# Taking the zero padding out of a 48-row matmul in an FP4 feed-forward kernel

## The chip, the cores and the metric

The kernel runs on one core of one Trainium2 chip. The metric is the device time of one execution in microseconds (us); before the change it is 612.85 us, the median of three runs (611.16 to 613.03).

## The reference

The input x has 4 sequences of 2048 tokens with 256 features. The first half of the layer is a linear state-space model with 16 states, the second a feed-forward block whose weights and activations are quantized to FP4 in blocks of 16:

```python
xB = einsum('bsh,nh->bsn', x, B); xD = einsum('bsh,oh->bso', x, D)
state_t = state_(t-1) @ A.T + xB_t                       # 16 states, over 2048 tokens
out = einsum('bsn,hn->bsh', states, C) + xD              # [tokens,16] x [16,256] + [tokens,256] x [256,256]
x1 = layernorm(x + layernorm(out) * gamma + beta)
h = silu(fp4(x1) @ fp4(w_gate).T) * (fp4(x1) @ fp4(w_up).T)   # 256 -> 704
result = layernorm(x1 + fp4(h) @ fp4(w_down).T)               # 704 -> 256
```

What concerns us is one term of `out`: the 16 states of each token times the matrix C.

## The kernel before

All products that need float32 accuracy are made of float32r matmuls: each operand is split into a high part (rounded to float32r) and a low part (the rest), and hi\*hi + hi\*lo + lo\*hi are added up in PSUM. A matmul here has three sizes: its contraction, which lies on the partitions of both operands (the rows of TensorE's array), the columns of the operand that is loaded into the array first (LDWEIGHTS, the engine PEld in the profile), and the columns that are streamed through it (MATMUL, the engine PE).

**Staging.** A first stage (0 to about 72 us) loads and transposes x into `xT`, quantizes and transposes the weights, and computes the states of all tokens by chunks of 8 (`chunk_states`, and the chain of small matmuls `link`, L959 to L979, whose operands have only the 16 state rows as contraction). The states end up in `statesHi` and `statesLo`, with eight positions of a chunk on 8 x 16 partitions. Then 64 tiles of 128 tokens go through the layer. `run` (L261) writes the order out by hand: every engine has a list of (operation, lag), and in step i it does the operation for tile i - lag. Steps 0 to 15 are written out, the rest is a loop of 8 steps a turn.

**One step of TensorE** is the list in L1075: six transposes of h (`h_turn`, L1062), twelve matmuls of the up projection (`gu1`, `gu2`), two transposes of x1 (`x_turn`, L1030), the seven matmuls of `layer`, eighteen of `ffn_down`, six of `gu0`. That is 51 pairs of load and matmul. Its waits on other engines refer to tiles that are some steps back, so that data is usually ready when TensorE gets there.

**The term that is changed.** For tile m the states of its 128 tokens lie on 16 partitions. SyncE's queue copies them three times by DMA into `stTile` (L378): high part on partitions 0 to 15, high part again on 16 to 31, low part on 32 to 47. `cStack` holds cHi, cLo, cHi on the same partitions (L356). One matmul then forms all three products at once. It is the first of the seven that add up in the bank `yb`, and the six others, L1009, have contraction 128:

```python
nc.tensor.matmul(yb[:, 0:H], stTile[:, r, :], cStack[:, :], start=True, stop=False)       # L1020
split_products(yb[:, 0:H], [((tHi.., tLo..), (dHi.., dLo..)) for c in range(KH)], first=False)
```

Both tiles have 128 partitions. Partitions 48 to 127 are set to zero once, by GpSimd (L423, L424), and add nothing to the product. SyncE waits for that (`s_pad`, L354) before it copies the parts of C into `cStack`, since a later memset would erase them; the copies of the states come later in the same queue.

Of the kernel before, what the change touches and what calls it, by code (L numbers as in the profile page):

```python
# [29 lines left out]
F32R = mybir.dt.float32r  # L30
# [4 lines left out]
P = 128  # L35
# [13 lines left out]
def ssm_fp4_ffn(nc, x, A, B, C, D, gamma, beta, w_gate, w_up, w_down, out):  # L49
    BATCH, SEQ, H = x.shape  # L50
    N = A.shape[0]
# [48 lines left out]
    RING = 4  # L100

    with ExitStack() as ctx:
        def sb(name, shape, dt=F32):
            return ctx.enter_context(nc.sbuf_tensor(name, shape, dt))
# [4 lines left out]
        def sem(name):  # L109
            return ctx.enter_context(nc.semaphore(name))  # L110
# [6 lines left out]
        beta_b = sb("beta_b", [P, H])  # L117
        dHi = sb("dHi", [P, KH, H], F32R)
        dLo = sb("dLo", [P, KH, H], F32R)
        cStack = sb("cStack", [P, H], F32R)  # L120
        wguHi = sb("wguHi", [P, KH, GU], F32R)
        wguLo = sb("wguLo", [P, KH, GU], F32R)
        wdHi = sb("wdHi", [P, NKD, H], F32R)
# [44 lines left out]
        htHi = sb("htHi", [P, 2, NKD, P], F32R)  # L168
        htLo = sb("htLo", [P, 2, NKD, P], F32R)
        xtTile = sb("xtTile", [P, RING, KH, P])  # L170
        stTile = sb("stTile", [P, RING, P], F32R)
        tHi = sb("tHi", [P, 2, KH, P], F32R)
        tLo = sb("tLo", [P, 2, KH, P], F32R)

# [38 lines left out]
        s_small = sem("s_small"); s_bcast = sem("s_bcast")  # L213
        s_wload = [sem(f"s_wload{q}") for q in range(4)]
        s_xload = [sem("s_xload0"), sem("s_xload1")]
        s_const = sem("s_const"); s_qpad0 = sem("s_qpad0"); s_qpad = sem("s_qpad"); s_cstack = sem("s_cstack"); s_pad = sem("s_pad")
        s_dT = sem("s_dT"); s_dDone = sem("s_dDone")
        s_pw = sem("s_pw"); s_pwc = sem("s_pwc"); s_g = sem("s_g"); s_gc = sem("s_gc")
        s_xt = sem("s_xt"); s_xtc = sem("s_xtc")
# [41 lines left out]
        def run(eng, ops, after={}):  # L261


            last = max(lag for _, lag in ops)

            def step(h, i, inside):
                for op, lag in ops:
                    if inside or 0 <= CHUNK * h + i - lag < TILES:
                        op(h, i - lag)

            for h in range(PEELED):
                for i in range(CHUNK):
                    step(h, i, False)
                    for extra in after.get(CHUNK * h + i, ()):
                        extra()
            with eng.Fori(PEELED, HALVES) as h:
                for i in range(CHUNK):
                    step(h, i, True)
            for i in range(last):
                step(HALVES, i, False)  # L280
# [9 lines left out]
        def w_target(g, low):  # L290

            _, what, k, n = W_GROUPS[g]
            src = wbanks[g % 3]
            if what == "gu":
                dst = (wguLo if low else wguHi)[:, :, k * P:(k + n) * P].rearrange("p c (r k) -> p r c k", k=P)
                return dst, src[:, 0:n * KH * P].rearrange("p (r c k) -> p r c k", r=n, c=KH)
            first = 0 if what == "dA" else KDA
            return ((wdLo if low else wdHi)[:, first:first + KDA, k * P:(k + 1) * P],
                    src[:, 0:KDA * P].rearrange("p (c k) -> p c k", k=P))

        def as_f32(ap):
            return ap.bitcast(F32)
# [15 lines left out]
        def _(sp):  # L318
# [32 lines left out]
            sp.dma_start(gamma_b[:, :], gamma.unsqueeze(0).to_broadcast([P, H])).then_inc(s_bcast, 16)  # L351
            sp.dma_start(beta_b[:, :], beta.unsqueeze(0).to_broadcast([P, H])).then_inc(s_bcast, 16)
            sp.wait_ge(s_dDone, 2)
            sp.wait_ge(s_pad, 1)  # L354
            for q, part_ in enumerate((cHi, cLo, cHi)):
                sp.dma_start(as_f32(cStack[N * q:N * q + N, :]), as_f32(part_)).then_inc(s_cstack, 16)  # L356
            load_x(5)
# [54 lines left out]
        def _(pool):  # L412
# [7 lines left out]
            nc.gpsimd.affine_select(out=ident[:, :], in_=ident[:, :], compare_op=ALU.not_equal, fill=1.0,  # L420
                                    base=0, pattern=[[-1, P]], channel_multiplier=1).then_inc(s_const, 1)
            nc.gpsimd.memset(qPad, 0.0).then_inc(s_qpad0, 1)
            nc.gpsimd.memset(as_f32(cStack[:, :]), 0.0)  # L423
            nc.gpsimd.memset(as_f32(stTile[:, :, :]), 0.0).then_inc(s_pad, 1)  # L424


            def w_norm(k):
# [678 lines left out]
```

## Time and profile before

| what | value |
|---|---|
| median of three runs | 612.85 us |
| the profiled execution's own time | 613.03 us |
| its span, from the first to the last instruction of the program | 611.2 us |
| share of the span: PE, PEld, DVE, ACT, POOL | 95%, 85%, 84%, 77%, 76% |
| share of PE in the chain that ended last | 92% |
| matmuls | 3705, of which L1020: 64 |

PE is TensorE streaming a matmul, PEld TensorE loading weights (it runs beside PE), DVE VectorE, ACT ScalarE, POOL GpSimd, SPq SyncE's queue. A form such as "16\*128 16x64" reads: loaded operand of 16 rows (contraction) and 128 columns, streamed operand of 16 rows and 64 columns. The recorded start of a matmul can be compared with the next start; its recorded end is modelled, so durations of matmuls overlap, and the pace is read from starts. float32 matmuls that are not float32r are recorded as two (x2) and take two passes.

### The profile page before, as it was taken

The page shows a single profiled execution, that of the slowest core. Times are in us where ns is not written, and L with a number is a line of the kernel's source. Part 1 is how long each engine was busy: PE and PEld are TensorE (multiplying, and loading weights), DVE is VectorE, ACT ScalarE, POOL GpSimd, SP SyncE. Part 2 cuts the span into 40 slices and gives each one's busy share as a digit, 9 for nine tenths or more (in the row PEclk, how much of TensorE's full clock was granted, in tenths as well). Part 3 has the DMA queues.
Part 4 walks back from the last instruction along what each step waited for, and adds up shares of the span by engine and source line. Part 5 has one row for each costly group of instructions (what it writes and reads, how often), then busy time and mean ns, then how long its engine had stood idle before and what let it go on. Part 6 is the DMA issues. An engine that isn't in the chain of part 4 may idle for free.

```text
span 611.2 us, 12675 instructions
## 1 busy us (share of the span) xinstructions
PE 579.6 (95%) x3705; PEld 521.4 (85%) x3705; DVE 514.5 (84%) x1226; ACT 472.2 (77%) x1422; POOL 466.2 (76%) x604
## 2 busy tenths in 40 slices
PE   5999966899999999999999999999999999999984
PEld 4777855799999999999999999999999999999874
DVE  2695115999999999999999999999999999999971
ACT  3445327778888888888888888888888888888763
POOL 1461126988888888888898888888888888888642
PEclk9999966999999999999999999999999999999997
DMA  6734021111112112111111111111111111100001
GB/s 235 291 109 137 22 57 40 47 40 38 56 56 56 56 56 56 56 55 55 55 55 55 55 54 54 52 53 52 55 55 55 54 55 55 54 27 17 19 20 41
DMA packets 46171, 38.32 MB, mean 63 GB/s; under 512 B 6912, under 2 KB 44864, under 8 KB 45120
## 3 DMA queue, kind: packets, MB, share of 16 engines
q1 hardware_dynamic: 46144, 37.99, 20.5%
q8 instruction: 13, 0.21, 0.1%
q14 instruction: 14, 0.11, 0.1%
HBM read 19.50 MB, written 8.39 MB: 46 GB/s over the span
## 4 chain that ended last, share of the span: by engine, by line
PE 92%; ACT 3%; DVE 2%; issue 1%; POOL 1%; DMA 1%; POOLq 0%; ACTq 0%
PE gu L1009 40%; PE turned L1009 22%; PE yb L1009 7%; PE turned L1062 7%; PE gu L941 3%; PE turned L941 2%; PE turned L1030 2%; PE yb L915 2%; PE gu L915 2%; PE yb L1020 1%; DMA scratch<-in_L_attn_x_dram 1%; PE turned L977 1%; ACT xT L528 1%; ACT htHi L630 0%; PE grid L968 0%
## 5 line engine op out<-in xcount | busy, mean ns | idle before, releaser
L1009 PE MATMUL gu<-wguHi,xtHi 128*128 128x512 f32 (+1 forms) x384 | 150.8, 393 | 2.1 <-DVE xtLo L802 2.0
L1009 PE MATMUL gu<-wguLo,xtHi 128*128 128x512 f32 (+1 forms) x384 | 145.4, 379 | 0.0
L1009 PE MATMUL gu<-wguHi,xtLo 128*128 128x512 f32 (+1 forms) x384 | 145.2, 378 | 0.0
L480 POOL TENSOR_TENSOR scratch<-scratch 128x704 f32<-128x704 f32 x64 | 92.3, 1442 | 34.9 <-DVE scratch L823 34.9
L1009 PE MATMUL turned<-wdHi,htHi 128*128 128x256 f32 x384 | 110.4, 287 | 3.8 <-DVE htLo L838 3.8
L1009 PE MATMUL turned<-wdHi,htLo 128*128 128x256 f32 x384 | 109.8, 286 | 0.0
L1009 PE MATMUL turned<-wdLo,htHi 128*128 128x256 f32 x384 | 108.9, 284 | 0.0
L485 POOL TENSOR_TENSOR scratch<-scratch 128x704 f32<-128x704 f32 x64 | 88.9, 1388 | 9.5 <-DVE scratch L833 9.4
L630 ACT CAST htHi<-turned 128x768 fp32r<-128x768 f32 x64 | 51.3, 802 | 42.1 <-PE turned L1062 42.1
L1009 PEld LDWEIGHTS gu<-wguHi,xtHi 128*128 128x128 f32 x384 | 72.9, 190 | 12.1 <-DVE xtLo L802 2.8
L1009 PEld LDWEIGHTS gu<-wguHi,xtLo 128*128 128x128 f32 x384 | 72.4, 189 | 11.4
L1009 PEld LDWEIGHTS gu<-wguLo,xtHi 128*128 128x128 f32 x384 | 73.0, 190 | 9.1
L1009 PEld LDWEIGHTS turned<-wdHi,htHi 128*128 128x128 f32 x384 | 73.5, 191 | 4.2 <-DVE htLo L838 4.2
L1009 PEld LDWEIGHTS turned<-wdLo,htHi 128*128 128x128 f32 x384 | 74.5, 194 | 0.0
L1009 PEld LDWEIGHTS turned<-wdHi,htLo 128*128 128x128 f32 x384 | 73.2, 191 | 0.0
L838 DVE TENSOR_TENSOR htLo<-turned,htHi 128x768 fp32r<-128x768 f32 x64 | 61.3, 958 | 13.2 <-ACT htHi L630 6.1
L465 POOL TENSOR_TENSOR tLo<-xtTile,tHi 128x256 fp32r<-128x256 f32 x64 | 47.3, 739 | 17.0 <-ACT tHi L609 17.0
L809 DVE TENSOR_TENSOR scratch<-scratch,gu 128x704 f32<-128x704 f32 x64 | 56.0, 874 | 1.8 <-PE gu L1009 1.8
L833 DVE SCALAR_TENSOR_TENSOR scratch<-grid,scratch 128x704 f32<-128x704 f32 x64 | 56.6, 884 | 0.0
L813 DVE TENSOR_REDUCE gu<-scratch 128x44 f32<-128x704 f32 x64 | 56.5, 883 | 0.0
L1062 PEld LDWEIGHTS turned<-ident,scratch 128*128 128x128 f32 x384 | 45.6, 140 | 10.8 <-POOL scratch L485 1.4
L1062 PE MATMUL turned<-ident,scratch 128*128 128x128 f32 x384 | 52.4, 273 | 1.9 <-POOL scratch L485 1.2
(171 smaller groups left out, 1560.5 us busy)
## 6 DMA issues: line engine op xcount, KB each, us to landing
scratch<-in_L_attn_x_dram SPq DMA_DIRECT2D x8, 1024.0 KB, 5.2
xtTile<-xT SPq DMA_DIRECT2D x64, 128.0 KB, 2.3
scratch<-in_L_attn_x_dram SPq DMA_DIRECT2D x64, 128.0 KB, 2.4
out_dram<-scratch SPq DMA_DIRECT2D x64, 128.0 KB, 1.9
stTile<-statesHi SPq DMA_DIRECT2D x128, 8.0 KB, 1.7
stTile<-statesLo SPq DMA_DIRECT2D x64, 8.0 KB, 1.7
scratch<-in_L_ffn_w_down_dram SPq DMA_DIRECT2D x1, 704.0 KB, 7.5
scratch<-in_L_ffn_w_up_dram SPq DMA_DIRECT2D x1, 640.0 KB, 6.0
```

The costliest lines, as they stand in the source:

```text
L465: nc.gpsimd.tensor_tensor(tLo[:, m % 2, :, :], xtTile[:, m % RING, :, :], as_f32(tHi[:, m % 2, :, :]), ALU.subtract).then_inc(s_tlo, 1)
L480: nc.gpsimd.tensor_tensor(blocks(hx[:, m % 2, :]), blocks(hx[:, m % 2, :]), each_block(hRc[:, m % 4, :], FB), ALU.mult).then_inc(s_xnh, 1)
L485: nc.gpsimd.tensor_tensor(blocks(hq[:, m % 2, :]), blocks(hq[:, m % 2, :]), each_block(hSc[:, m % 4, :], FB), ALU.mult).then_inc(s_qh, 1)
L630: nc.scalar.copy(htHi[:, m % 2, :, :].rearrange("p c k -> p (c k)"), ht).then_inc(s_hi, 1)
L809: nc.vector.tensor_tensor(hx[:, m % 2, :], silu[:, m % 2, :], gu[:, FF:GU], ALU.mult).then_inc(s_h, 1)
L813: nc.vector.tensor_reduce(amH, blocks(hx[:, m % 2, :]), AX_X, ALU.max, apply_absolute_value=True).then_inc(s_ham, 1)
L833: nc.vector.scalar_tensor_tensor(out=hq[:, m % 2, :], in0=hm, scalar=LEAST, in1=hx[:, m % 2, :], op0=ALU.max, op1=ALU.subtract, reverse1=T ...
L838: nc.vector.tensor_tensor(htLo[:, m % 2, :, :].rearrange("p c k -> p (c k)"), ht, as_f32(htHi[:, m % 2, :, :]).rearrange("p c k -> p (c k) ...
L915: ins = nc.tensor.transpose(to[:, q * P:(q + 1) * P], xRaw[:, h % 2, (t * KH + q) * P:(t * KH + q + 1) * P], ident[:, :])
L941: ins = nc.tensor.matmul(fBank[b // BPP][:, b % BPP * CPB:(b % BPP + 1) * CPB], gPad[:, c, N * t:N * t + P], xT[:, t, c, b * CPB:(b + 1) * ...
L1009: ins = nc.tensor.matmul(to, l, r, start=(first and q == 0), stop=(q == len(passes) - 1))
L1062: ins = nc.tensor.transpose(ht[:, q * P:(q + 1) * P], hq[:, m % 2, row:row + P], ident[:, :])
```

## The change

`cStack` and `stTile` are declared with 3 x 16 = 48 partitions instead of 128, the two memsets go, and with them the semaphore `s_pad` and SyncE's wait on it. L1020 is written as before, but its operands now have 48 rows: the loaded one is 48x128, the streamed one 48x256. Nothing else is moved; the places of the tiles in each partition's memory stay.

```diff
-        cStack = sb("cStack", [P, H], F32R)
+        cStack = sb("cStack", [3 * N, H], F32R)
...
-        stTile = sb("stTile", [P, RING, P], F32R)
+        stTile = sb("stTile", [3 * N, RING, P], F32R)
...
-        s_const = sem("s_const"); s_qpad0 = sem("s_qpad0"); s_qpad = sem("s_qpad"); s_cstack = sem("s_cstack"); s_pad = sem("s_pad")
+        s_const = sem("s_const"); s_qpad0 = sem("s_qpad0"); s_qpad = sem("s_qpad"); s_cstack = sem("s_cstack")
...
             sp.wait_ge(s_dDone, 2)
-            sp.wait_ge(s_pad, 1)
             for q, part_ in enumerate((cHi, cLo, cHi)):
...
             nc.gpsimd.memset(qPad, 0.0).then_inc(s_qpad0, 1)
-            nc.gpsimd.memset(as_f32(cStack[:, :]), 0.0)
-            nc.gpsimd.memset(as_f32(stTile[:, :, :]), 0.0).then_inc(s_pad, 1)
```

## Rows read from the trace of the kernel before

**Rows 1.** Windows: stretch, length; busy us and count by engine; TensorE's granted clock, DMA.
```profile
72.00:110.00 38.00, 28.14 (x135) 22.85 (x134) 14.72 (x47) 16.98 (x53) 17.30 (x27) 0.73 0.20 51
211.20:560.00 348.80, 348.80 (x2304) 320.65 (x2303) 331.85 (x812) 306.38 (x946) 311.79 (x406) 1.00 0.18 52
```

**Rows 2.** Chain that ended last, 203.4 to 211.6 us: start, us, what.
```profile
203.78 0.12 PE yb L1020
...
211.52 0.12 PE yb L1020
```

**Rows 3.** Line L1020: count, duration ns min/median/max, first and last start us, forms.
```profile
L1020 PE MATMUL yb<-cStack,stTile x64: 357/363/553, 72.7 to 559.3; 128*128 128x256 f32 x64
```

**Rows 4.** Waits, 100 to 560 us: total us, times, longest.
```profile
ACT htHi L630 <- PE turned L1062: 29.1, 58, 1.9
```

**Rows 5.** Timeline of PE around one L1020, 165.02 to 165.25 us.
```profile
164.84 0.27 PE L1030 MATMUL turned<-ident,scratch 128*128 128x128 f32 x1
164.87 0.36 PE L1020 MATMUL yb<-cStack,stTile 128*128 128x256 f32 x1
165.07 0.28 PE L1009 MATMUL yb<-dHi,tHi 128*128 128x256 f32 x1
165.19 0.28 PE L1009 MATMUL yb<-dLo,tHi 128*128 128x256 f32 x1
```

**Rows 6.** Timeline of PEld in the same stretch.
```profile
164.85 0.19 PEld L1020 LDWEIGHTS yb<-cStack,stTile 128*128 128x128 f32 x1
164.96 0.19 PEld L1009 LDWEIGHTS yb<-dHi,tHi 128*128 128x128 f32 x1
```

**Rows 7.** Timeline of PE around a 16-row pair, four windows, 62.0 to 63.13 us.
```profile
61.83 0.27 PE L932 MATMUL turned<-ident,scratch 128*128 128x128 f32 x1
62.03 0.32 PE L971 MATMUL gu<-carry,sRev 16*128 16x64 f32 x1
...
62.19 0.27 PE L971 MATMUL gu<-carry,sRev 16*128 16x64 f32 x1
62.39 0.48 PE L941 MATMUL turned<-xT,gPad 128*128 128x256 f32 x1
...
62.71 0.38 PE L941 MATMUL turned<-xT,gPad 128*128 128x256 f32 x1
...
62.92 0.38 PE L941 MATMUL turned<-xT,gPad 128*128 128x256 f32 x1
```

**Rows 8.** Timeline of PEld there, 62.00 to 62.15 us; in brackets, idle before it.
```profile
62.03 0.29 PEld L971 LDWEIGHTS gu<-carry,sRev 16*128 16x128 f32 x2 [0.17 <-issue]
```

**Rows 9.** Timeline of PE, 72 to 112 us: L1020 while the pipeline fills.
```profile
79.00 0.36 PE L1020 MATMUL yb<-cStack,stTile 128*128 128x256 f32 x1 [1.75 <-POOL tLo L465]
...
79.80 0.27 PE L1009 MATMUL yb<-dHi,tLo 128*128 128x256 f32 x1
80.00 1.89 PE L959 MATMUL grid<-fLast,sRev 16*128 16x64 f32 x14
...
93.30 0.55 PE L1020 MATMUL yb<-cStack,stTile 128*128 128x256 f32 x1 [2.38 <-DVE scratch L770]
93.65 0.42 PE L1009 MATMUL yb<-dHi,tHi 128*128 128x256 f32 x1
```

**Rows 10.** Groups by form, PEld: count, busy us, mean ns, idle before.
```profile
L1020 PEld LDWEIGHTS yb<-cStack,stTile 128*128 128x128 f32 x64 | 12.3, 193 | 5.1 <-issue 2.8 <-POOL tLo L465 2.1
L959 PEld LDWEIGHTS gu<-fLast,sRev 16*128 16x128 f32 x14 | 1.7, 190 | 0.2 <-issue 0.2
```

**Rows 11.** Chain, 20 to 80 us: 128-row matmuls with 64 streamed columns.
```profile
63.95 1.73 PE gu L977 x16
```

**Rows 12.** Timeline of POOL, 0 to 60 us.
```profile
2.82 0.51 POOL L424 MEMSET stTile<- 128x512 f32 x1
17.21 1.49 POOL L431 TENSOR_TENSOR scratch<-scratch,wAm 128x768 f32<-128x768 f32 x1 [13.88 <-DVE wAm L705]
```

**Rows 13.** Timeline of SyncE's queue, 0 to 110 us: the first copy into cStack.
```profile
26.54 0.58 SPq L356 DMA_DIRECT2D cStack<-xtHi  x1
```

## The prediction

> **What bounds the kernel now.** I read the windows first, to see which stretch belongs to which engine. From 211 to 560 us TensorE is busy 348.80 of 348.80 us at the full granted clock, 1.00, while VectorE, ScalarE and GpSimd are busy 95%, 88% and 89% of it [rows 1]. In the stretch from 72 to 110 us, while the pipeline fills, it is busy 28.14 of 38.00 us and its clock is mixed. The chain of waits for a step of the loop consists of TensorE alone and comes back to L1020 every 7.74 us (203.78 to 211.52) [rows 2]. The waits say the same from the other side: ScalarE's h_hi waits 58 times for TensorE's transposes [rows 4]; nobody in the loop makes TensorE wait. So each ns added to TensorE's own sequence is a ns of the kernel, 59 times: L1020 runs 64 times, the last at 559.3 us [rows 3], and (559.3 - 110) / 7.74 = 58 periods lie between the first one after 110 us and that. The other five lie in the fill.
>
> Then I looked at how L1020 sits among its neighbours. Starts are what counts. The last transpose of L1030 starts at 164.84, L1020 at 164.87, the first L1009 at 165.07, the second at 165.19 [rows 5]: 0.35 us from the transpose to the second L1009, three steps of about 0.12. What makes this pace possible is in the loads: the weights of L1020 begin to load at 164.85, as the transpose ahead starts to stream, and those of the first L1009 at 164.96, beside L1020 [rows 6]. A load is always hidden behind the stream before it.
>
> **The memsets and the wait.** The second memset ends at 3.33 us, and GpSimd then idles 13.88 us for VectorE until 17.21 [rows 12]; SyncE arrives at the removed wait only at 26.5 us [rows 13], 23 us after its condition was met. Cover for both is complete; I price them at 0. At most they are worth the memset's 0.51 us and its smaller neighbour, if something in the start-up hung on them, and nothing does. The copies into the two tiles move the same 16-partition slices as before.
>
> **L1020 with 48 rows, by duration.** The columns are the same, 128 loaded and 256 streamed. The load of 16 rows by 128 columns takes 190 ns in the trace, that of 128 rows 193 ns [rows 10], so fewer rows save nothing, and I exclude a gain here.
>
> **L1020 with 48 rows, by its neighbours.** The trace has no 48-row matmul, but it has 16-row ones between 128-row ones, and there the pace breaks, on both sides:
> - Going in: the last 128-row transpose starts at 61.83, the 16-row L971 at 62.03 [rows 7]. PEld stood idle 0.17 us before that, for "issue", that is for nothing the profile shows [rows 8]. After a float32r matmul with 256 columns it is the same: 79.80 to 80.00 [rows 9]. That is 0.20 us, in which the matmul ahead streams (0.11) and then some 0.09 go by before the load may even start. Step one of the new L1020: 0.20.
> - Its own turn: the two loads of L971 take 0.29 together, 0.18 each, so the second starts at 62.14; the next 128-row load starts at 62.39, with its matmul [rows 7, 8]. 0.25 = load 0.11 + stream of 64 columns in two passes, some 0.06 + again 0.09. L1020 streams 256 columns in one pass, 0.12 by the pace in [rows 5]. Step two: 0.25 + 0.06 = 0.31.
> - Coming out: the first 128-row matmul after the 16-row pair has its load in the open: 62.39 to 62.71 is 0.32, the next interval is 0.21 [rows 7]. So 0.11 more on an interval of 0.12. Step three: 0.22 (the load is a little less than 0.11).
>
> Sum 0.20 + 0.31 + 0.22 = 0.73 us, where 0.35 stands now: **+0.38 us a tile**. It is the price of a change in the number of array rows, paid twice: two drains of 0.09 and two loads of 0.10 that nothing hides.
>
> The bounds from the same rows. The L971 pair takes 0.88 from 61.83 to 62.71; at the pace of 128-row matmuls (1.73 / 16 = 0.11 [rows 11], and 0.21 for the one that streams 256 float32 columns) it would be 3 x 0.11 + 0.21 = 0.54, so 0.34 are lost there: a low end, as less is streamed in the open. If only the way in cost something and the way out nothing, the bare minimum with a switch would be half, 0.19. A high end is 0.88 - 0.35 = 0.53, which charges the whole pair to a single matmul. I take 0.38, which goes by the nearest rows step by step.
>
> The Trainium skill has a rule on this, in "TensorEngine Tiling (Array Packing)", section "Key Properties": changing the tiling mode drains TensorE; and its list of modes has 128, 64 and 32 rows, with 64 for a contraction of up to 64. By it 48 rows would be such a mode and the sum would be the one above. Against it stands "TensorE: Matmul & The Clock Gate", section "LDWEIGHTS (loading the stationary operand)", by which the time of a load goes by columns and not by rows; the trace agrees (190 and 193 ns), and by that rule alone the change would be worth nothing.
>
> **The five in the fill.** Where TensorE waits before L1020 (1.75 us for GpSimd at 79.00, 2.38 us for VectorE at 93.30 [rows 9]) the way in is hidden and 0.53 - 0.32 = 0.21 us remain; at 93.30 the clock is low, the step to the first L1009 takes 0.35 instead of 0.20, and 0.2 becomes about 0.35. Two more lie in TensorE's own sequence (0.38, and perhaps 0.5 at the low clock), and one may vanish in later waits. Together some 1.5 us.
>
> **Sum.** 59 x 0.38 = 22.4, plus 1.5, is 23.9 us. The profiled execution took 613.03 us, 0.18 above the median; 613.0 + 23.9 = 636.9, and with the median's offset 636.8. I say **637 us**, 3.9% slower. No other engine becomes the bound: with a period of 8.1 us instead of 7.74 they all have more slack.
>
> **Rivals.**
> - A, no switch at all. All short operands in the trace have 16 rows; 48 may be handled with the full array of 128, as any number above some limit must be. This is the side on which the change is not slower. It is decided by one thing: whether 48 rows are run with another shape of the array than 128. If not, L1020 keeps its 0.23 between the transpose and the first L1009, and the time is 612.9. For it: nothing in the trace shows a number between 16 and 128. Against: each passage between 16 and 128 rows, with 16 or with 128 loaded columns, shows the break, and 48 uses two of four quarters of the array, so a half-array shape fits it.
> - B, the break costs on one side only, since the half of the array that L1020 does not use may take part of the next load early: 0.19 a tile, 59 x 0.19 + 0.8 = 12, so 625 us. Against: on the way out of L971, where seven eighths of the rows were unused, the 128-row load still came late [rows 7].
> - C, more than 0.43 a tile: a longer drain for sums that go on in the same bank (L1020 opens the sum in `yb` that L1009 continues; the 16-row pairs are followed by another bank), or TensorE's clock at the low one of its two levels for longer in the fill, as in the stretch with 0.73 granted. With 0.53 a tile: 59 x 0.53 + 2 = 33, so 646 us. Against a fall of the clock in the loop: TensorE would still be working 95% of the time.
>
> **Chances.** Forecast (0.25 to 0.43 a tile) 0.80, A 0.11, B 0.06, C 0.03. The range holds 0.25 to 0.43 a tile: 613 + 64 x 0.25 = 629, and 613 + 64 x 0.43 = 641 (rounded up); it leaves out A, B and C, together 0.20. Slower by over 0.3% (what can be told from no change here, 1.8 us): forecast, B and C, 0.89, and a little less for a mix with A: 0.88. Within 0.3%: nearly all of A, 0.10. Faster by more: 0.02, if without a switch the shorter operands save a few tens of ns a tile after all.
>
> **What the profile of the changed kernel would show.** L1020 with a form 48\*128; PEld idle 0.17 us for "issue" before its load, 64 times; 0.20 from the last L1030 to L1020, 0.31 from L1020 to L1009, 0.22 to the next, against 0.03, 0.20, 0.12; a period of 8.11 us in the chain; TensorE still the whole chain from 110 us on; the start-up unchanged up to 72 us. A period of 7.74 proves A, one near 7.93 B. A clock below 1.00 between 110 and 560 us, or waits of TensorE for another engine in the loop, would show that I have misread what bounds it.

## The result

| | before | after |
|---|---|---|
| median | 612.86 us (4 runs) | 635.62 us (634.6 to 637.58, 4 runs) |
| profiled execution's own time | 613.03 us | 634.62 us |
| its span | 611.2 us | 632.8 us |

The median rose by 22.8 us. The ratio, which takes in three more runs of the kernel after, is 1.0382, 95% interval [1.0356, 1.0409]: the change costs 3.8%. The forecast was 637 us.

The page of the kernel after, its parts 1 and 2 (busy us, share of the span, instructions; then the granted clock in 40 slices). Line numbers are three lower than before, so L1017 is L1020, L1006 is L1009, L1027 is L1030:

```profile
PE 602.9 (95%) x3705; PEld 525.8 (83%) x3705; DVE 514.5 (81%) x1226; ACT 477.8 (75%) x1422; POOL 465.6 (74%) x602
...
PEclk9999957999999999999999999999999999999996
```

TensorE is still busy 95% of a longer span, and everything else has a smaller share. The windows of the kernel after, which answer to [rows 1], show it without a gap in the loop:

```profile
118.00:218.00 100.00, 100.00 (x632) 88.55 (x631) 90.78 (x221) 82.31 (x252) 84.02 (x110) 1.00 0.17 48
218.00:581.00 363.00, 363.00 (x2279) 321.63 (x2278) 328.45 (x807) 307.90 (x936) 309.19 (x401) 1.00 0.17 50
```

Its chain of waits, 297 to 314 us (start, us, what), answers to [rows 2]. TensorE is all of it, and L1017 comes back after 8.12 to 8.13 us (the median of starts is 8.127, before 7.733), and now holds 0.31 us of each period instead of 0.12:

```profile
302.68 2.47 PE gu L1006 x12
305.14 0.22 PE turned L1027 x2
305.36 0.31 PE yb L1017
305.67 0.91 PE yb L1006 x6
306.58 2.16 PE turned L1006 x18
```

The timelines of PE and PEld around one L1017 (start, us, operation; in brackets, idle before it) answer to [rows 5, 6]:

```profile
304.98 0.38 PE L1027 MATMUL turned<-ident,scratch 128*128 128x128 f32 x2
...
305.29 0.38 PE L1017 MATMUL yb<-cStack,stTile 48*128 48x256 f32 x1
305.60 0.38 PE L1006 MATMUL yb<-dHi,tHi 128*128 128x256 f32 x1
305.82 0.28 PE L1006 MATMUL yb<-dLo,tHi 128*128 128x256 f32 x1
...
305.29 0.18 PEld L1017 LDWEIGHTS yb<-cStack,stTile 48*128 48x128 f32 x1 [0.17 <-POOL tLo L462]
305.60 0.19 PEld L1006 LDWEIGHTS yb<-dHi,tHi 128*128 128x128 f32 x1
305.71 0.19 PEld L1006 LDWEIGHTS yb<-dLo,tHi 128*128 128x128 f32 x1
```

Look at the two loads of 305.29 and 305.60. Each starts together with its own matmul, and not beside the one ahead, as the third does at 305.71. From the last transpose (305.09, the second of the two that the first row merges) it is 0.20 to L1017, then 0.31, then 0.22: 0.73 us where 0.35 stood.

There is a trap in the bracket. The 0.17 us of idle time are put down to GpSimd's tLo here and in 42 of the 64 tiles, and to "issue" in nearly all the others. In [rows 8] the same 0.17 stand before a 16-row load that waits for no tLo, and the experiments below keep the 0.20 whatever is ahead. What the page names is the last semaphore that it can see, not the cause.

### The profile page after: what moved, and what is told of

Read it like the earlier page. It is cut to its first block, busy times and chain, and to the rows that moved or that the text cites. A ratio compares the mean times of both kernels' runs of the same rounds, so it can differ in the third digit from the quotient of the medians.

```text
span 632.8 us, 12672 instructions
## 1 busy us (share of the span) xinstructions
PE 602.9 (95%) x3705; PEld 525.8 (83%) x3705; DVE 514.5 (81%) x1226; ACT 477.8 (75%) x1422; POOL 465.6 (74%) x602
## 4 chain that ended last, share of the span: by engine, by line
PE 90%; ACT 3%; DVE 2%; issue 1%; DMA 1%; POOL 1%; SPq 1%; POOLq 0%; DVEq 0%; ACTq 0%
PE gu L1006 39%; PE turned L1006 21%; PE yb L1006 9%; PE turned L1059 7%; PE yb L1017 3%; PE turned L1027 2%; PE gu L938 2%; PE yb L912 2%; PE gu L912 1%; DMA scratch<-in_L_attn_x_dram 1%; PE turned L938 1%; ACT xT L525 1%; PE turned L974 1%; SPq L377 1%; POOL scratch L482 0%
## 5 line engine op out<-in xcount | busy, mean ns | idle before, releaser
L1006 PE MATMUL gu<-wguHi,xtHi 128*128 128x512 f32 (+1 forms) x384 | 151.0, 393 | 1.3 <-DVE xtLo L799 1.3
L1006 PE MATMUL gu<-wguLo,xtHi 128*128 128x512 f32 (+1 forms) x384 | 145.6, 379 | 0.0
L1006 PE MATMUL gu<-wguHi,xtLo 128*128 128x512 f32 (+1 forms) x384 | 145.5, 379 | 0.0
L1006 PE MATMUL turned<-wdHi,htHi 128*128 128x256 f32 x384 | 109.9, 286 | 3.8 <-DVE htLo L835 3.8
L1006 PE MATMUL turned<-wdLo,htHi 128*128 128x256 f32 x384 | 109.2, 284 | 0.0
L1006 PE MATMUL turned<-wdHi,htLo 128*128 128x256 f32 x384 | 108.4, 282 | 0.0
L1006 PEld LDWEIGHTS gu<-wguHi,xtHi 128*128 128x128 f32 x384 | 73.0, 190 | 11.4 <-DVE xtLo L799 2.1
L1006 PEld LDWEIGHTS gu<-wguHi,xtLo 128*128 128x128 f32 x384 | 72.6, 189 | 11.7
L1006 PEld LDWEIGHTS gu<-wguLo,xtHi 128*128 128x128 f32 x384 | 72.8, 189 | 9.1
L1006 PEld LDWEIGHTS turned<-wdHi,htHi 128*128 128x128 f32 x384 | 72.6, 189 | 4.2 <-DVE htLo L835 4.2
L1006 PEld LDWEIGHTS turned<-wdHi,htLo 128*128 128x128 f32 x384 | 73.8, 192 | 0.0
L1006 PEld LDWEIGHTS turned<-wdLo,htHi 128*128 128x128 f32 x384 | 73.0, 190 | 0.0
L842 DVE SCALAR_TENSOR_TENSOR scratch<-turned,scratch 128x256 f32<-128x256 f32 x64 | 27.2, 424 | 42.5 <-PE turned L1006 42.5
```

The lines of the kernel that those rows point to most:

```text
L842: nc.vector.scalar_tensor_tensor(out=x1[:, j, :], in0=db, scalar=1.0, in1=x1[:, j, :], op0=ALU.mult, op1=ALU.add, accum_out=sum3[:, j:j + ...
L1006: ins = nc.tensor.matmul(to, l, r, start=(first and q == 0), stop=(q == len(passes) - 1))
```

## The experiments

All ratios are to the kernel before, run on the same chip; periods are medians over the loop's tiles in one profile. The rows shown are from the chain of waits (start, us, what) or the timeline of PE (start, us, operation).

**Is it the rows of the matmul, or the smaller tiles and the missing memsets?** e1 takes the kernel before, with tiles, memsets and SyncE's wait as they were:

```diff
-nc.tensor.matmul(yb[:, 0:H], stTile[:, r, :], cStack[:, :], start=True, stop=False)
+nc.tensor.matmul(yb[:, 0:H], stTile[0:3 * N, r, :], cStack[0:3 * N, :], start=True, stop=False)
```

> Kernel before with its 128-partition tiles, both memsets and SyncE's wait; only the matmul of the states' term reads partitions 0 to 47. Theory (the array's shape is changed and changed back, 0.39 us a tile): period 8.13 us, ratio to before 1.037 to 1.038, as with the whole change; the 1.5 us that the start-up was shorter after the change come back if the memsets or the wait had cost them, and don't depend on the kernel if they are a matter of when TensorE's clock rises. Rival (the loss comes with the smaller tiles or the missing memsets, not with the matmul's rows): period 7.73 us, ratio 1.000.

Measured: period 8.127 us, 636.54 us, ratio 1.038 [1.035, 1.0409]. The whole loss is in this one slice. Tiles, memsets and the wait play no part in it.

**Which numbers of rows?** e2 and e3 are e1 with 96 and with 64 for `3 * N`.

> As e1, but the matmul reads 96 partitions (48 of them zero). Theory: the array has shapes of 32, 64 and 128 rows, 96 rows run in the full one; period 7.73 us, ratio 1.000. Rival (any number under 128 costs the break): period 8.13 us, ratio 1.038.

> As e1, but the matmul reads 64 partitions (16 of them zero). Theory: 64 rows are the same shape as 48, period 8.13 us, ratio 1.038. Rival (the break comes from a number of rows that fills no shape exactly, 48 not being 32, 64 or 128): period 7.73 us, ratio 1.000.

Measured: 96 rows, period 7.747 us, ratio 1.0009 [0.9989, 1.0029]; 64 rows, period 8.127 us, ratio 1.0372 [1.0343, 1.0401]. The chain of e2 and, under it, its timeline, with 0.21 from L1020 to the next start:

```profile
309.16 0.22 PE turned L1030 x2
309.38 0.12 PE yb L1020
```

```profile
309.13 0.36 PE L1020 MATMUL yb<-cStack,stTile 96*128 96x256 f32 x1
309.34 0.28 PE L1009 MATMUL yb<-dHi,tHi 128*128 128x256 f32 x1
```

The timeline of e3, with 0.31:

```profile
307.00 0.38 PE L1020 MATMUL yb<-cStack,stTile 64*128 64x256 f32 x1
307.31 0.38 PE L1009 MATMUL yb<-dHi,tHi 128*128 128x256 f32 x1
```

The break does not come from an odd number of rows (64 has it), nor from being under 128 (96 has not). 48 and 64 behave alike, and so do 96 and 128. Where between 64 and 96 the limit lies, no run shows.

**Does each visit pay?** In e4 only the odd tiles read 48 rows:

```diff
+rows = 3 * N if m % 2 else P
+nc.tensor.matmul(yb[:, 0:H], stTile[0:rows, r, :], cStack[0:rows, :], start=True, stop=False)
```

> As e1, but only the odd tiles read 48 partitions, the even ones all 128. Theory: the price is paid by each visit to the other shape, so half of it: 32 x 0.39 = 12.5 us, ratio 1.019 to 1.020, two tiles 15.86 us apart. Rival (the price hangs on something that the whole loop pays, such as a slower clock or another engine that falls behind): not half; the full 1.038 or nothing.

Measured: ratio 1.0187 [1.0154, 1.022], half the loss. The chain of e4 shows a paying and a free tile in turn, 15.86 us for both (301.45 to 317.31):

```profile
301.45 0.31 PE yb L1021
...
309.58 0.12 PE yb L1021
...
317.31 0.31 PE yb L1021
```

**By the visit, or by the matmul?** e5 and e6 have a second 48-row matmul, against a tile of zeros, right behind the first or behind the six 128-row ones:

```diff
 nc.tensor.matmul(yb[:, 0:H], stTile[:, r, :], cStack[:, :], start=True, stop=False)
+nc.tensor.matmul(yb[:, 0:H], stTile[:, r, :], cZero[:, :], start=False, stop=False)   # e5: here
 split_products(yb[:, 0:H], ..., first=False)
+nc.tensor.matmul(yb[:, 0:H], stTile[:, r, :], cZero[:, :], start=False, stop=True)    # e6: here
```

> Kernel after, with a second 48-row matmul (states times a tile of zeros, 128x256, adds nothing to the sum) right behind the first, ahead of the six 128-row ones. Theory (paid by each visit to the other shape): the second one costs only its pace, 0.12 us a tile: period 8.25 us, ratio to before 1.037 + 64 x 0.12 / 613 = 1.050. Rival (paid by each short matmul): + 0.39 + 0.12, period 8.64 us, ratio 1.09.

> Same work as e5, but the second 48-row matmul stands behind the six 128-row ones. Theory: two visits, 2 x 0.39 + 0.12 = 0.90 us over before: period 8.63 us, ratio 1.037 + 64 x 0.51 / 613 = 1.090. Rival (paid once a tile, whatever the order): as e5, 1.050.

Measured: together, period 8.240 us, ratio 1.0519 [1.046, 1.0579]; apart, 8.620 us, ratio 1.0883 [1.0826, 1.094]. The same work, and the two orders lie 0.38 us a tile apart. In the chain of e5 the second one costs its pace:

```profile
301.78 0.31 PE yb L1019
302.09 0.11 PE yb L1020
302.20 0.91 PE yb L1008 x6
```

in that of e6 it pays like the first, and so does what follows it (2.35 instead of 2.16 us for the eighteen of ffn_down):

```profile
301.70 0.31 PE yb L1019
302.02 0.91 PE yb L1008 x6
302.92 0.31 PE yb L1022
303.23 2.35 PE turned L1008 x18
```

**Is the sum in the same bank part of it?** In e7 the 48-row matmul stands last of the seven; what follows writes another bank. This was the mechanism of rival C.

```diff
-nc.tensor.matmul(yb[:, 0:H], stTile[:, r, :], cStack[:, :], start=True, stop=False)
 split_products(yb[:, 0:H], ..., last=False)
+nc.tensor.matmul(yb[:, 0:H], stTile[:, r, :], cStack[:, :], start=False, stop=True).then_inc(s_y, 1)
```

> Kernel after with the 48-row matmul last of the seven that add up in one bank, ahead of the 128-row matmuls of ffn_down into another bank. Theory: the place does not matter, period 8.13 us, ratio to before 1.037. Rival (part of the price is the wait for the sum in the same bank before 128-row matmuls may go on with it): the way out is shorter, below 0.31 us from the 48-row start to the next start, and the ratio is below 1.030.

Measured: ratio 1.0345 [1.0297, 1.0393], which alone doesn't tell the two apart; the timeline of e7 does:

```profile
306.07 0.28 PE L1006 MATMUL yb<-dHi,tLo 128*128 128x256 f32 x1
306.28 0.38 PE L1019 MATMUL yb<-cStack,stTile 48*128 48x256 f32 x1
306.59 0.38 PE L1006 MATMUL turned<-wdHi,htHi 128*128 128x256 f32 x1
306.81 0.28 PE L1006 MATMUL turned<-wdLo,htHi 128*128 128x256 f32 x1
```

0.21, 0.31, 0.22, as with the same bank. Its period is 8.087 us, 0.04 less than after. About half of that lies outside the seven, in the twelve matmuls of the up projection, which take 2.45 us here and 2.47 in the kernel after (302.68 above), though no tile was moved. There is no 128-row kernel in this order to compare with, so I leave the 0.04 open.

**Do the array's columns make a shape too?** e9 adds to the kernel before a matmul of 128 rows and 64 loaded columns against zeros, e10 is its control with 128.

```diff
+nc.tensor.matmul(yb[0:64, 0:H], stTile[:, r, 0:64], cZero[:, :], start=False, stop=False)   # e10: 128 for 64
```

> Kernel before plus one matmul behind L1020 that adds zeros to the sum: 128 rows, but only 64 loaded columns (64 of the output's partitions), 256 streamed. Theory, if columns of the array make a shape as rows do: 0.39 for the visit plus its own pace of 0.12: period 8.24 us, ratio 1.05. If only rows do: as e10, period 7.85 us, ratio 1.012.

> Control of e9: the same extra matmul with all 128 columns loaded. Both: only its pace, period 7.85 us, ratio 1.012.

Measured: 7.860 and 7.853 us, ratios 1.013 [1.0087, 1.0173] and 1.0103 [1.0061, 1.0145]. The chain of e9:

```profile
306.69 0.12 PE yb L1022
306.81 0.12 PE yb L1023
306.93 0.72 PE yb L1011 x6
```

L1023 with its 64 columns costs 0.12 us and delays nobody. The form of all 64 of them (line L1023 of e9: count, duration ns min/median/max, first and last start us, form):

```profile
L1023 PE MATMUL yb<-cZero,stTile x64: 279/281/415, 72.2 to 566.0; 128*64 128x256 f32 x64
```

So 64 loaded columns, with all 128 rows, do not break the pace; 48 or 64 rows, with all 128 columns, do.

**The rule turned round.** If visits to a small shape cost, the kernel before pays for some as well: its chain of small sums in the first stage. e8 widens the operands of that chain for the first half of the batches to 128 rows and 128 loaded columns, with no matmul more. In the rows that are added at least one of the two operands is zero, so the sums stay as they were:

```diff
-power = sb("power", [N, 2 * SQUARES, N])
+power = sb("power", [P, 2 * SQUARES + P // N - 1, N])        # zero outside the 16 rows; sRev, fLast, carry: P partitions too
...
-nc.tensor.matmul(to[0:N, 0:SPP], pwT(LOG_C + LOG_S + k - 2), mine[:, :, 1:], ...)
+nc.tensor.matmul(to[:, 0:SPP], flat(power[:, at:at + SUPER, :]), mine[:, :, 1:], ...)   # rows 16.. of `to` unused
```

> The opposite of the change, on the kernel before: for the first half of the batches the small matmuls of the chain (L959, L965, L968, L971), 16 rows and partly 16 loaded columns so far, get 128 rows of zeros-padded operands and 128 loaded columns; outputs beyond the 16 rows are not read. Theory (each of 8 visits to a small shape costs about 0.3 us in the stage up to 72 us, where TensorE is nearly all of the chain): between the last transpose ahead of L971 and the second matmul behind it 0.55 us instead of 0.88, the period of that stage 1.75 instead of 2.04 us, and 8 x 0.3 = 2.4 us off the total: 610.4 us, ratio 0.996. Rival (the drains there hide a wait for VectorE, which adds to the chain of sums and now shows): the matmuls come closer, and TensorE waits for VectorE by as much; ratio 1.000.

Measured: 607.61 us (606.36 to 609.37), ratio 0.9914 [0.9886, 0.9942]. It beats both kernels, and it is twice the gain that I expected, so my sum was not the whole story. From the first L959 to the first L1020 it takes 23.25 us (46.07 to 69.32) where it took 24.61: 1.36 us. The other part is not in that stage at all: the loop's period is 7.687 us, though no instruction of the loop was changed. What had changed for the loop is where its tiles lie, since the wider `power` pushes all later ones up by 7 x 16 x 4 = 448 bytes in each partition. Two kernels take the two apart. e11 has the push alone, e12 the padding alone:

```diff
+shift = sb("shift", [P, 7 * N])                              # e11: behind power, unused
...
-power = sb("power", [N, 2 * SQUARES, N])                     # e12: a placeholder here,
+placeOfPower = sb("placeOfPower", [N, 2 * SQUARES, N])       # and the wide power behind all others
```

> Kernel before with an unused tile of 448 bytes a partition declared where e8's wider tile pushed all later ones up; no instruction is changed. In e8 the loop's period was 7.687 instead of 7.733 us, without a change in the loop. Theory (the pace of TensorE's loop hangs a little on where the tiles lie): period 7.69 us, first L1020 at 71 to 74 us as in the other profiles, 59 x 0.046 = 2.7 us off, ratio 0.9955. Rival (it came with e8's other instructions): period 7.73, ratio 1.000.

> e8 with its wider tile declared behind all the others and a placeholder of the old size in its place, so that the later tiles lie where they lie in the kernel before. Theory: period 7.73 us, and what is left is the gain of the padded chain alone, the 1.35 us that e8 showed between the first L959 and the first L1020: ratio 0.998. Rival (the padding sped up the loop too): period 7.69 us, ratio 0.991.

Measured: e11 610.07 us, ratio 0.9945 [0.992, 0.9969], period 7.667 us; e12 610.97 us, ratio 0.9974 [0.9957, 0.9992], period 7.733 us. So both are real, and together (0.9945 x 0.9974 = 0.992) they make e8's ratio within its interval. The chain of e11, to hold against e12's under it (start, us, what): eighteen matmuls of ffn_down in 2.11 and 2.16 us, twelve of the up projection in 2.45 and 2.47, with the same instructions.

```profile
304.08 2.11 PE turned L1010 x18
...
308.25 2.45 PE gu L1010 x12
```

```profile
304.44 2.16 PE turned L1018 x18
...
308.65 2.47 PE gu L1018 x12
```

My price for the padding, 8 x 0.3 = 2.4 us, was too high: e12 gains 1.36 us between the first L959 and the first L1020, as e8 does. The timeline of e12 has the two recorded matmuls of one step at 55.20 and the next step's at 57.05: a period of 1.85 us, where I expected 1.75 and the kernel before has 2.04. I had taken the whole break off. But a load of 128 columns takes 190 ns where the 16 columns of L968 take 89, and the padded pair still needs 0.17 us of its own (55.20 to 55.37), where the 16-row pair with its break took 0.21 (55.92 to 56.13). The timelines of e12 and of the kernel before:

```profile
55.20 0.33 PE L970 MATMUL gu<-carry,power 128*128 128x64 f32 x2
57.05 0.33 PE L970 MATMUL gu<-carry,power 128*128 128x64 f32 x2
```

```profile
55.92 0.28 PE L968 MATMUL gu<-carry,power 16*16 16x64 f32 x2
57.95 0.28 PE L968 MATMUL gu<-carry,power 16*16 16x64 f32 x2
```

The rival has a part too. In one of the eight steps TensorE waits for VectorE, and there the wait grew as the breaks went: 0.60 us in the kernel before (first row), 0.78 in e12 (second row). That step became no shorter.

```profile
52.65 0.28 PE L968 MATMUL gu<-carry,power 16*16 16x64 f32 x2 [0.60 <-DVE carry L731]
52.19 0.44 PE L970 MATMUL gu<-carry,power 128*128 128x64 f32 x2 [0.78 <-DVE carry L734]
```

## Why the prediction was right, step by step

- **What bounds the kernel:** TensorE's own sequence. It held: in the loop TensorE has no gap before or after, and a price paid on each tile came through one to one in the period, as in e1 and e3 to e6.
- **Memsets and wait, 0:** held as far as it can be seen. e1 keeps them and has the same ratio as the change.
- **The price of a tile:** the sum was 0.20 + 0.31 + 0.22 against 0.35, +0.38. The 0.35 is made of 0.03, 0.20 and 0.12, and not of three steps of about 0.12. Measured 0.20, 0.31, 0.22, and the period rose by 0.394 (7.733 to 8.127). The 0.01 that is missing lies in rounding and in some 6 ns by which the other matmuls of the seven became slower. From the seventh L1020 to the last, 57 periods, the kernel lost 22.4 us (118.47 to 559.27 before, 118.38 to 581.60 after).
- **That 48 rows count as another shape:** the step on which the sign hung, and which no row of before could show; the forecast had 0.11 on the other side. e2 and e3 show it: 48 goes with 64, 96 with 128. The Trainium skill's rule in "TensorEngine Tiling (Array Packing)", "Key Properties", that a change of mode drains TensorE, fits what the runs show for rows (PEld idle for 0.17 us, 0.20 from the last transpose to L1017). That page also has 128 rows by 64 columns among its modes, in "Available Configurations". The matmul of e9 has that form and pays nothing, but no trace shows in which mode it ran, so e9 does not test the rule for columns.
- **The fill, +1.5:** the forecast had 1.5 us for five tiles and a full 0.38 for the sixth, 1.9 together. From the first L1020 to the seventh it took 1.38 us longer (45.75 to 47.13). The sixth cost almost nothing (110.95 to 118.47 before, 110.84 to 118.38 after): TensorE waits for VectorE in it, 1.91 us before and 1.54 after, and the price went into that wait. So 59 full prices were one or two too many; 57 are seen. The term also moves with the clock of the execution: the same stretch was 0.88 us longer than before in e1 and 2.95 in e3, with a granted clock from 72 to 118 us of 0.78 in e1, 0.70 in e3, 0.78 before and 0.74 after.
- **What was missed: the start-up.** I said it would be unchanged. The first L1020 came at 71.25 instead of 72.72 us, and the tail behind the last one took 51.2 instead of 52.0 (0.73 less); so the profile's difference is 22.4 + 1.4 - 1.5 - 0.7 = 21.6 and not 23.9. The start-up is not the change's doing. The same 32 matmuls of `chunk_states` take 8.47 us in the profile before, 7.17 after, and in e1 and e3, which have the same start-up with both memsets, 8.85 and 7.17. The timelines of the kernel before and of the kernel after:

```profile
25.25 8.47 PE L941 MATMUL gu<-xT,gPad 128*128 128x256 f32 x32
```

```profile
25.06 7.17 PE L938 MATMUL gu<-xT,gPad 128*128 128x256 f32 x32
```

The timeline of e1:

```profile
25.31 8.85 PE L941 MATMUL gu<-xT,gPad 128*128 128x256 f32 x32
...
73.19 0.35 PE L1020 MATMUL yb<-cStack,stTile 48*128 48x256 f32 x1
```

and of e3:

```profile
25.24 7.17 PE L941 MATMUL gu<-xT,gPad 128*128 128x256 f32 x32
...
71.42 0.39 PE L1020 MATMUL yb<-cStack,stTile 64*128 64x256 f32 x1
```

  What differs is the pace at their beginning: the matmuls start 0.43 us apart and then, to the end, 0.22. The first six intervals are slow before and the first eight in e1 (the last of them in part), none after and in e3. In e2 the view of windows has the granted clock for the same change of pace. It goes from the lower of TensorE's two levels (1.2 GHz) to the higher (2.4 GHz) within these 32 matmuls:

```profile
23.40:27.20 3.80, 3.80 (x12) 3.08 (x10) 3.70 (x7) 1.29 (x3) 2.27 (x2) 0.50 0.83 306
27.30:33.00 5.70, 5.70 (x32) 4.85 (x31) 5.60 (x7) 0.90 (x2) 4.22 (x3) 1.00 0.19 65
```

  For the kernels before and after that view gives 1.00 throughout, so there the clock is read from the pace alone. The shorter tail was not followed up; over the other profiles the tail lies between 51.0 and 52.6 us.
- **What the profile would show:** a period of 8.11 (8.13), the form 48\*128, the three intervals: yes. "Issue" 64 times before L1017: no, 42 of them are put down to tLo.
- **Rivals:** A (no switch) is out by the result and e2 shows where it would have been true, at 96 rows. B (one side only) is out by the 0.31 and 0.22 on the way out. C (more than 0.43 a tile) is out by the 0.39; that the bank has no part in it is shown by e7, and the granted clock from 118 to 581 us was 1.00.

## What to carry to other kernels

Between 128-row matmuls, a float32r matmul of 48 or 64 rows and 256 streamed columns cost 0.39 us more than its pace, in TensorE's time: no load runs beside the matmul ahead on the way in, its own load is in the open, and the next 128-row load too. Where TensorE is the bound, fill such operands up with zeros to the full array (96 rows did as well), or put the short ones side by side, so that one visit pays for all (e5 shows it for two). Look for them in the timeline of PEld: a load that starts together with its own matmul, twice in a row, with the form's first number changing there.

## What the runs showed of the hardware that I had not expected

- The price hangs on the number of rows: 48 and 64 pay it (e1, e3), 96 does not (e2). 64 loaded columns with all 128 rows cost the normal 0.12 us (e9).
- Where the tiles lie in each partition changes TensorE's pace with nothing else changed: 448 bytes of unused memory ahead of them made the loop's period 7.667 instead of 7.733 us, 0.9945 [0.992, 0.9969] of the time (e11), while 1024 bytes ahead of nearly all of them (e10) left the neighbours' pace as it was (7.853 = 7.733 + 0.12). Most of the gain lies in the eighteen matmuls of ffn_down (2.11 instead of 2.16 us, just under 3 ns each). Which tiles have to lie how is open. Nor is the push alone what counts: e8, with the same push, had 7.687, and in e7 the twelve of the up projection gained 0.02 us with no tile moved.
